# Mixture of experts: the slot map inverted on the chip, rows gathered by the experts and added into the output in memory

**Trace summary.** One profiled execution on the slowest core, in us unless ns is written; L12 is line 12 of the kernel. 1 busy time (PEld: TensorE's weight loads), 2 busy tenths in 40 slices (PEclk: granted clock), 3 DMA queues, 4 the chain that ended last, 5 costly groups with the idle time before them and its releaser, 6 DMA issues. The chain is left out here.

```text
span 2860.5 us, 51481 instructions
## 1 busy us (share of the span) xinstructions
PE 2396.7 (84%) x19475; PEld 2115.3 (74%) x19475; DVE 1863.0 (65%) x5135; ACT 1494.6 (52%) x4431; POOL 523.8 (18%) x393
## 2 busy tenths in 40 slices
PE   7728999999999899999999999999997203999960
PEld 5517888888788888888788888878887203999960
DVE  4556777777777777777777777777775721554523
ACT  1135675666667566666756656675674001444520
POOL 4440011001001100100110010001000243233226
PEclk9858999999999999999999999999998556999985
DMA  8722224324322432432242243224224013223226
GB/s 291 242 82 96 83 82 155 104 82 136 116 89 78 160 104 82 141 111 82 89 153 99 82 146 113 82 89 148 89 89 135 21 64 116 93 95 112 75 89 164
DMA packets 143373, 319.05 MB, mean 112 GB/s; under 512 B 16256, under 2 KB 80040, under 8 KB 143152
## 3 DMA queue, kind: packets, MB, share of 16 engines
q1 hardware_dynamic: 125696, 288.45, 30.2%
q0 software_dynamic: 6144, 16.79, 2.2%
q10 hardware_dynamic: 11312, 10.86, 1.2%
HBM read 275.53 MB, written 40.52 MB: 110 GB/s over the span
## 5 line engine op out<-in xcount | busy, mean ns | idle before, releaser
L853 ACT ACTIVATE arena<-bank,nmx 128x256 f32<-128x256 f32 x1024 | 480.2, 484 | 58.7 <-DVE nmx L1288 57.5
L1044 PE MATMUL bank<-parts 128*128 128x256 f32 x3072 | 416.4, 286 | 25.8 <-DVE parts L1283 25.8
L1044 PEld LDWEIGHTS bank<-parts 128*128 128x128 f32 x3072 | 389.9, 193 | 30.7 <-DVE parts L1283 29.3
L859 ACT ACTIVATE arena<-bank 128x512 f32<-128x512 f32 x456 | 251.4, 598 | 288.4 <-PE bank L1074 288.4
L1297 DVE TENSOR_SCALAR arena<-arena,rrec 128x256 f32<-128x256 f32 x1024 | 326.8, 361 | 18.0
L1288 DVE TENSOR_REDUCE nmx<-bank 128x2 f32<-128x512 f32 x512 | 333.1, 683 | 3.1
L725 POOL TENSOR_TENSOR rstd<-veps,minus_half 128x2 f32<-128x2 f32 (+1 forms) x56 | 42.8, 764 | 1420.7 <-DVE veps L246 1420.7
L1074 PE MATMUL bank<-ident,arena 128*128 128x128 f32 x2048 | 279.7, 280 | 12.7 <-DVE arena L1297 12.7
L1082 PE MATMUL bank<-arena 128*64 128x256 f32 x2048 | 277.5, 391 | 12.7 <-ACT arena L864 12.4
L1065 PEld LDWEIGHTS bank<-parts 64*128 64x128 f32 x3072 | 199.5, 187 | 105.0 <-issue 90.3
L1065 PE MATMUL bank<-parts 64*128 64x256 f32 x3072 | 252.2, 297 | 9.9 <-ACT arena L853 9.9
(11 more groups left out here) (251 smaller groups left out, 3699.2 us busy)
## 6 DMA issues: line engine op xcount, KB each, us to landing
parts<-cut_tiles SPq DMA_DIRECT2D x384, 512.0 KB, 3.5
cut_tiles<-parts SPq DMA_DIRECT2D x24, 512.0 KB, 4.0
ctx_nat<-in_ctx_dram SPq DMA_DIRECT2D x16, 512.0 KB, 4.4
attn<-in_L_ffn_wg_dram SPq DMA_DIRECT2D x7, 1024.0 KB, 4.9
attn<-in_L_ffn_wu_dram SPq DMA_DIRECT2D x7, 1024.0 KB, 7.0
attn<-in_L_ffn_wd_dram SPq DMA_DIRECT2D x7, 1024.0 KB, 5.4
xg<-in_x_dram SPq DMA_DIRECT2D x12, 512.0 KB, 4.7
dispatched<-arena ACTq DMA_DIRECT2D x11, 512.0 KB, 8.6
```

Of the source, the lines that this page charges most:

```text
L853: last = act.activation(probs[N % 2][u][:, t, :], bank[u][:, t * S:(t + 1) * S], ACT.Exp, bias=nmx[:, u, t:t + 1], accum_out=rsum[:, u, t: ...
L859: act.activation(pT[u][:, :, :], bank[2 + u][:, :].rearrange("p (k q) -> p k q", k=BT), ACT.Copy).then_inc(pT_saved, 1)
L1044: last = pe.matmul(b[:, w * S:(w + 1) * S], tile[i][:, w, k, :], src[j][:, k, cols], start=(k == 0 and n == 0), stop=(k == DK - 1 and n == 2))
```

**Starting point.**

| what | before |
|---|---|
| time, median of 3 runs | 2863.96 us (2860.75 to 2865.4) |
| the profiled execution: its time, its span | 2862.24 us, 2860.5 us |
| TensorE busy, VectorE, ScalarE, GpSimd | 84%, 65%, 52%, 18% |
| DMA, 20 to 120 us | busy share 0.74 to 1.00 |
| routing and scatter, 2240 to 2340 us | TensorE busy 22.2 of 100 us, granted clock 0.50 |
| experts, 2500 to 2720 us | TensorE busy 217.4 of 220 us, granted clock 1.00 |
| last block and end, 2760 to 2861 us | TensorE busy 7.6 of 101 us, GpSimd 62.4 |

**Reference program.**

```python
def _L1_ffn_ref(x, router_w, wg, wu, wd):          # E = 8, K = 2, CF = 1.25
    xf = x.reshape(-1, D)                          # N = 4096 rows of 256
    capacity = max(1, int(CF * N / E))             # 640
    probs = jax.nn.softmax(xf @ router_w.T, axis=-1)
    topw, topi = jax.lax.top_k(probs, K)
    topw = topw / (topw.sum(-1, keepdims=True) + 1e-06)
    fe, fw, ft = topi.reshape(-1), topw.reshape(-1), jnp.repeat(jnp.arange(N), K)
    order = jnp.lexsort((-fw, fe))
    se, sw, st = (fe[order], fw[order], ft[order])
    ...
    keep = rank < capacity
    pos = jnp.where(keep, rank, capacity)
    disp = jnp.zeros((E, capacity + 1, D), x.dtype).at[se, pos].set(xf[st])[:, :capacity]
    g = jnp.einsum('ecd,edf->ecf', disp, wg)
    u = jnp.einsum('ecd,edf->ecf', disp, wu)
    eo = jnp.einsum('ecf,efd->ecd', jax.nn.silu(g) * u, wd)
    gathered = eo[se, jnp.minimum(pos, capacity - 1)]
    contrib = gathered * (sw * keep.astype(x.dtype))[:, None]
    return jnp.zeros_like(xf).at[st].add(contrib).reshape(B, L, D)

x = x + _L1_ffn_ref(_layernorm(x), L1_ffn_router_w, L1_ffn_wg, L1_ffn_wu, L1_ffn_wd)
```

**Change tried.**

`dispatched`, `expert_out` and the copy of x3 in memory are gone, and with them the zero fill, the scatter of the normed rows and the last block. Group by group the third block now stores x3 straight into the output and its normed rows into `x3_normed_rows`. The routing block turns the map from token to slot into one from slot to token and one from slot to weight, by products with one-hot matrices that add up in PSUM (slot = 128 * block + row; 64 products with 3 x 40 columns). 48 products with one column find, for each expert, a token that it doesn't take, for slots that stay empty. Each expert gathers its 5 tiles of rows by indirect DMA, ScalarE and VectorE scale its 5 result tiles by their slots' weights, and GpSimd adds each into the output by an indirect DMA with add, one at a time. The loop over the experts is unrolled.

```diff
-                act.wait_ge(zero_tile, 1)
-                act.wait_ge(row_loaded, 16)
-                for i in range(ZERO_DMAS):
-                    n = min(ZERO_ROWS, TRASH - i * ZERO_ROWS)
-                    act.dma_start(disp[i * ZERO_ROWS:i * ZERO_ROWS + n, :].rearrange("(p r) d -> p (r d)", p=P),
-                                  zero_rows[:, 0:n * D // P]).then_inc(zeroed, 16)
...
-                    sp.dma_start(x3_tiles[:, GT * g:GT * (g + 1), :], z[:, :, :]).then_inc(x3_stored, 16)
+                    sp.dma_start(out_tiles[:, GT * g:GT * (g + 1), :], z[:, :, :]).then_inc(x3_stored, 16)
+
+                def store_x3n(g):
+                    sp.wait_ge(x3_normed, g + 1)
+                    sp.dma_start(x3n_tiles[:, GT * g:GT * (g + 1), :], ctx_nat[:, :, :]).then_inc(x3n_stored, 16)
...
-                pool.wait_ge(slots_ready, 4)
-                for t in range(NT):
-                    for slot in (slot1, slot2):
-                        pool.indirect_dma_start(disp[:, :], bass.IndirectOffsetOnAxis(ap=slot[:, t:t + 1], axis=0),
-                                                attn[:, t * D:(t + 1) * D], None).then_inc(scattered, 16)
-                pool.wait_ge(scattered, 16 * 2 * NT)
...
+                for n in range(SPARES):
+                    e, k = divmod(n, SPARE_T)
+                    pe.wait_ge(place_ready, n + 1)
+                    pe.matmul(bank[6][:, e:e + 1], at_row[n % RING_A], token_f[:, k:k + 1], start=(n == 0),
+                              stop=(n == SPARES - 1), skip_group_check=True).then_inc(inverted, 1)
+                for n in range(PLACED):
+                    at = SPARES + n
+                    pe.wait_ge(place_ready, at + 1)
+                    pe.matmul(bank[7][:, 0:3 * BLOCKS], at_row[at % RING_A], at_block[:, n].rearrange("p w b -> p (w b)"),
+                              start=(n == 0), stop=(n == PLACED - 1)).then_inc(inverted, 1)
...
+                def row(at):
+                    nonlocal rows
+                    if rows >= RING_A:
+                        dve.wait_ge(inverted, rows - RING_A + 1)
+                    dve.tensor_scalar(at_row[rows % RING_A], iota_row, at, None, ALU.is_equal).then_inc(place_ready, 1)
+                    rows += 1
+                for e in range(E):
+                    for k in range(SPARE_T):
+                        row(spare_rank[:, k, e:e + 1])
...
+                hot = at_block[:, :, 2, :]
+                link(dve.tensor_tensor(hot, iota_row[:, 0:BLOCKS].unsqueeze(1).to_broadcast([P, PLACED, BLOCKS]),
+                                       block_of.unsqueeze(2).to_broadcast([P, PLACED, BLOCKS]), ALU.is_equal))
+                for c in range(2):
+                    mine = slice(c * NT, (c + 1) * NT)
+                    dve.tensor_tensor(at_block[:, mine, 0, :], hot[:, mine, :],
+                                      token_f.unsqueeze(2).to_broadcast([P, NT, BLOCKS]), ALU.mult)
+                    dve.tensor_tensor(at_block[:, mine, 1, :], hot[:, mine, :],
+                                      top_w[:, c, :].unsqueeze(2).to_broadcast([P, NT, BLOCKS]), ALU.mult)
+                for n in range(PLACED):
+                    row(place[:, n:n + 1])
...
             @block.gpsimd
             def _(pool):
+                def gather(e):
+                    for t in range(ET):
+                        n = e * ET + t
+                        pool.indirect_dma_start(x_e[:, t, :], None, x3n_dram[:, :],
+                                                bass.IndirectOffsetOnAxis(ap=slot_token[:, n:n + 1], axis=0)).then_inc(x_in_e, 16)
+
+                def scatter(e):
+                    for t in range(ET):
+                        n = e * ET + t
+                        if n:
+                            pool.wait_ge(eo_added, 16 * n)
+                        pool.wait_ge(eo_saved[t], e + 1)
+                        pool.indirect_dma_start(out_rows, bass.IndirectOffsetOnAxis(ap=slot_token[:, n:n + 1], axis=0),
+                                                eo_tile[t], None, compute_op=ALU.add).then_inc(eo_added, 16)
+
+                def cut_next(e):
                     for j in (1, 3):
...
+                    pool.wait_ge(turned_e, e + 2)
+                    if e + 2 < E:
+                        gather(e + 2)
+                    pool.wait_ge(down_loaded, 16 * (e + 1))
+                    pool.wait_ge(down_done, ET * (e + 1))
...
+                gather(0)
+                pool.wait_ge(turned_e, 1)
+                gather(1)
+                for e in range(E - 1):
+                    cut_next(e)
+                    scatter(e)
+                scatter(E - 1)
+                pool.wait_ge(eo_added, 16 * ET * E)
...
-                        act.activation(eo_tile[t], bank[DOWN[t]][:, 0:D], ACT.Copy).then_inc(eo_saved, 1)
+                        act.activation(eo_tile[t], bank[DOWN[t]][:, 0:D], ACT.Copy,
+                                       scale=slot_weight[:, e * ET + t:e * ET + t + 1]).then_inc(eo_saved[t], 1)
...
-            @block.gpsimd
-            def _(pool):
-                for t in range(NT):
-                    if t >= RING:
-                        pool.wait_ge(added, t - RING + 1)
-                    for c, gath in enumerate((gath1, gath2)):
-                        pool.indirect_dma_start(picked[c][t % RING], None, eo[:, :],
-                                                bass.IndirectOffsetOnAxis(ap=gath[:, t:t + 1], axis=0)
-                                                ).then_inc(gathered[t % RING], 16)
```

More of the change, by code:

```diff
@@ L132, in build @@
         rrec = sb("rrec", [P, 2, BT])
[L133 to L137, removed]
+        slot_token = sb("slot_token", [P, BLOCKS], U32)
+        slot_weight = sb("slot_weight", [P, BLOCKS])
         def carve(tensor, sizes):
@@ L191, in build @@
         ctx_tiles = ctx_in.rearrange("b s d -> (b s) d").rearrange("(t p) d -> p t d", p=P)
[L192 to L195, removed]
+        x3n_tiles = x3n_dram.rearrange("(t p) d -> p t d", p=P)
+        out_rows = out.rearrange("b s d -> (b s) d")
+        out_tiles = out_rows.rearrange("(t p) d -> p t d", p=P)
         def kd(w):
@@ L626, in build @@
         x3T_saved = sem("x3T_saved")
-        x3_saved = sem("x3_saved")
+        x3n_stored = sem("x3n_stored")
         logits_done = sem("logits_done")
@@ L702, in _ @@
                             store_x3(g - 1)
+                        if g and r == 8:
+                            store_x3n(g - 1)
                         if r == 12 and g < G - 1:
@@ L708, in _ @@
                             if g:
-                                sp.wait_ge(x3_saved, g)
+                                sp.wait_ge(x3n_stored, 16 * g)
                                 sp.wait_ge(x3_turned, 2 * g)
@@ L715, in _ @@
                 store_x3(G - 1)
+                store_x3n(G - 1)
                 sp.wait_ge(x3_stored, 16 * G)
+                sp.wait_ge(x3n_stored, 16 * G)
             @block.gpsimd
@@ L790, in _ @@
                 power(every)
-                save_x3(G - 1)
             @block.scalar
@@ L1587, in build @@
         pre_done = sem("pre_done")
+        place_ready = sem("place_ready")
+        inverted = sem("inverted")
         slots_ready = sem("slots_ready")
-        scattered = sem("scattered")
         expert_cut = carve(parts, [2 * DK * NFE * P] * 2 + [NFE * D] * 2 + [DK * CAP] * 2 + [NFE * CAP] * 2)
@@ L1612, in build @@
         thr_q, sel_q, trial_q, below_q, part_q, flag_q, *step_q = (xg2[:, 600 + i:601 + i] for i in range(8))
+        iota_i = xg2[:, 640:640 + P].bitcast(INT)
+        iota_row = xg2[:, 768:768 + P]
+        place, block_of = (xg2[:, 896 + 64 * i:960 + 64 * i] for i in two)
+        by_c = lambda v: v.rearrange("p (c t) -> p c t", c=2)
+        SPARE_T = (CAP + P) // P
+        spare = xg2[:, 608:608 + E]
+        spare_rank = tmp[:, 0:SPARE_T, :]
+        PLACED = 2 * NT
+        SPARES = E * SPARE_T
+        RING_A = 8
+        at_row = [arena[:, 5120 + r * P:5120 + (r + 1) * P] for r in range(RING_A)]
+        at_block = attn[:, 0:PLACED * 3 * BLOCKS].rearrange("p (n w b) -> p n w b", n=PLACED, w=3)
+        by_slot = attn[:, PLACED * 3 * BLOCKS:PLACED * 3 * BLOCKS + BLOCKS]
         TURNED = NT * E // P
@@ L1634, in build @@
         TINY = 2.0 ** -126
+        ROUND = 1.5 * 2.0 ** 23
         COUNTS = 1 + len(DOUBLINGS) + HALVINGS
@@ L1641, in _ @@
                 pool.iota(token_i[:, :], [[P, NT]], base=0, channel_multiplier=1).then_inc(iota_set, 1)
+                pool.iota(iota_i, [[1, P]], base=0, channel_multiplier=0).then_inc(iota_set, 1)
                 for j, (_, hi, lo) in enumerate(first):
@@ L1699, in link @@
                     dve.wait_ge(r_own, steps[0])
-                dve.wait_ge(iota_set, 2)
+                dve.wait_ge(iota_set, 3)
+                dve.tensor_copy(iota_row, iota_i)
                 dve.tensor_copy(iota_e, expert_i[:, :, :])
@@ L1806, in _ @@
```

(144 more changed lines are left out.)

25 lines of the change are left out of this document (3 added, 22 removed).

**Predicted.** The prediction took the kernel up to the routing as bound by TensorE, which it also saw busy throughout the experts. Its terms summed as 2864 - 8 - 78 - 82 + 63 + 8 = 2767 us, range 2735 to 2825.

**Outcome.** Faster: a run takes 4.2% less time than it did.

| what | before | after |
|---|---|---|
| time, median | 2864.68 us (4 runs, 2860.75 to 2866.39) | 2743.40 us (4 runs, 2740.58 to 2748.33) |
| ratio after to before, 95% interval | | 0.958 (0.9563 to 0.9598) |
| the profiled execution: its time, its span | 2862.24 us, 2860.5 us | 2740.58 us, 2738.8 us |
| TensorE busy, VectorE, ScalarE, GpSimd | 84%, 65%, 52%, 18% | 89%, 68%, 54%, 18% |

What follows compares the result with a forecast made beforehand.

Steps and rivals of the forecast that it cites:

- the inversion: Routing: 112 one-hot rows on VectorE with a float32 product each, bound by TensorE's products, plus tables and sums; +63 us.
- The zero fill: Start: its twelve issues on ScalarE stand ahead of the first tanh, for which TensorE waits 8.0 us; -8 us.
- The scatter between routing and experts: Last slot number to first expert's transposes: 92.7 us, mostly 64 scatters, replaced by barrier and five gathers, about 14; -78 us.
- The tail: After the last expert tile: 92 us of gathering and adding become some 10 as scatters with add follow down products; -82 us.
- The adds in the experts: Each expert: five chained scatters with add, 4 to 5 us each, just fit GpSimd's 24 us idle; +8 us spill.
- The way to a slower kernel that the prediction named: Experts: an add takes about 8.5 us, seven experts each held up 18 to 20; about 2890 us, chance of slower 0.07.
- the price of one with 120 columns: Routing: a float32 product with 120 columns costs 0.75 us at half clock, interpolated between 8 columns (0.45) and 256 (1.1).
- The tables and sums of VectorE, 8 net: Routing: VectorE's tables and sums between the one-hot products add 8 us net, within the +63.

**Why the prediction was right, and which term was mis-sized.**

The prediction said 2767 us, 97 less; it is 2743, 121 less. Its mechanism holds; its price for the inversion does not.

The main cause of the outcome is the end of two stretches in which GpSimd alone issued 64 indirect DMAs, 1.27 and 1.25 us apart, while TensorE had nothing to do: 80.6 us less between the last slot number and the first expert's transposes, and 78.7 us less behind the last expert tile. The kernel before with half of these DMAs left out took 2782.4 us, 80 less, and lost 43 us in the one stretch and 39 in the other. Since GpSimd waited for nothing between two scatters, and for 0.9 us in all of the 64 gathers, it is the issues that set both and not the transfers. The changed kernel with only its output side undone took 2819.5 us: of the gain 43 us belong to the input side and the zero fill, and 76 to the output side.

- The zero fill. Predicted -8 from TensorE's wait for a tanh behind twelve issues of ScalarE; in the profiled pair the first block ended 9.4 us earlier, and 8.5 of it arrived at the routing. That the number came out is in part luck. In the traces of the other three kernels without the zero fill (output side undone, each tile added twice, fewer spare products) TensorE waits for no such tanh either, but its first long products took 2.08 us for four records in place of 1.13, and the second block began at 116.1 to 118.1 us, where before it was 117.9. What the term is worth in an execution thus lies between nothing and 9 us; the zero fill was not taken out by itself, and why the first products are fast or slow is open.
- The scatter between routing and experts. Predicted 92.7 us, replaced by 14 for a barrier, five gathers and their landing: -78. It is 12.4 in place of 93.0, -80.6. Right.
- The tail. Predicted 92 us, replaced by some 10: -82. It is 14.1 in place of 92.8, -78.7: five adds of 4.1 us each follow the down product, whose tiles come every 2.9 us, so the chain falls behind it. The overlap is as predicted, 3 us too good.
- The adds in the experts. Predicted that an add takes 4 to 5 us and that five just fit in GpSimd's 24 idle us, with 8 us for spill. An add takes 4.0 us, the first of each of six experts 6.3 to 7.7, and the spill is 0.4 us in all eight experts. Two things that the forecast left out nearly cancel: the five gathers of the next expert take 6.2 us more of GpSimd's time, and GpSimd also idled 6.3 us in each expert before, where it waited for the down product. How near the edge it is shows the kernel that adds each tile twice: 2866.8 us, with TensorE held 78 us by GpSimd's weight cuts. The way to a slower kernel that the prediction named, a longer chain of adds, exists; the chain is not that long.
- The inversion. Predicted +63, measured +45.0; this is the mis-sized term, and with the 8 us of spill it is nearly the whole difference. That the products are on the path and that TensorE sets their pace was right, and so was the price of one with one column: 0.45 us were counted, and 48 took 20.6 us at the half clock, 0.43 each. The fault was the price of one with 120 columns, 0.75 us by a straight line from 8 up to 256 columns. At the half clock it took 0.43 too: in both rows the matmul records start 0.213 us apart, two to a product. The weight loads are busy as long as the products in both (6.00 of 6.00 us with one column, 3.55 and 3.55 at the start of the map), so that a product with few columns seems to cost its weight load; that is argued from the records, and no run separated the two. The clock rose 5.8 us into the map's products, and from there one took 0.22 us; TensorE set the pace still, as VectorE's first ten rows come 0.20 us apart and the later ones wait for a free buffer. So the 64 products took 17.7 us on the path; of the 20.6 us of the 48, 17.8 are on it, as VectorE, ahead by its free buffers, ran its sums beside the last 3. Together that is 35.5, where 55 were counted as the middle of 70 at the half clock and 40 at the full. An estimate from these figures: of the 34 us between 70 and 35.5 the price of the 120-column products makes 21, the clock 10 and the overlap with VectorE most of the rest. The tables and sums of VectorE, 8 net, are about 9.5.

On the issues of GpSimd the Trainium skill bears, in "Perfetto Trace Analysis", section "What 'DMA-bound' means": an issuing engine whose track is solid with DMA slices is itself the bound, and the slice is the making of descriptors, not the moving of data. The trace agrees: slices of 0.96 us, 0.30 us between them, and the rows land 2.4 us after the issue. The same skill, in "DMA: Bandwidth & Descriptors", section "Anatomy of one DMA — SWDGE (gpsimd) path", fits a DMA issued by GpSimd by 2.0 us plus its bytes at 436 GB/s; for 128 KB that is 2.3 us, an estimate from the page. The plain scatter's 2.4 us agrees. The plain gathers of the last block, with a median of 4.2 at a DMA share of about 0.75, do not, and the add, with a median of 3.8 from issue to landing, is 1.4 us above the scatter.

**What to carry to other kernels.**

A stretch in which one engine issues small indirect DMAs is priced by their number times the distance of two issues, and is best moved under another engine's work rather than made faster; before that, sum up the issuing engine's work for one round of the loop that is to hide it, with the latency of every issue that has to wait for the one before. Here that sum was 40 us of 44.5 and cost nothing; with 20 us more it took the whole gain back.

The price of a small float32 product isn't found on a straight line between other widths: here one with 1 column and one with 120 both cost 0.43 us at the half clock. Look for a row of the same width, or give the term a range. And when one engine feeds another through a few buffers, take the price from the engine that sets the pace: VectorE's 48 rows in 17.8 us are not the price of TensorE's 48 products.

What is left in this kernel: 40 of the 48 spare products, whose absence made the kernel 14.8 us faster and the routing 17.2 us shorter; they matter only where an expert's slots stay empty.

**What the runs showed of the hardware.**

- An indirect DMA with add occupies GpSimd 1.55 us for 128 rows of 1 KB, one without 0.96. Its landing took 3.0 to 7.4 us, median 3.8. In the first six experts the first add is the slow one, 6.3 to 7.7 us to the next issue against 4.0, and a load of 1 MB of weights is issued at that moment (2467.01, with the add at 2467.13); the last two experts, without such a load, have 4.0 and 4.1 for the first too (2689.86 to 2693.85). That the load is the cause was not run by itself.
- TensorE's granted clock stayed at 0.50 (1.2 GHz) through 20.6 us in which it was busy with one-column float32 products without a gap, and rose to 1.00 (2.4 GHz) 5.8 us into a row of 120-column ones that began after 10.5 us of idle time.
- A float32 product with fresh weights took 0.43 us at the half clock with 1 column and with 120; with 120 it took 0.22 us at the full clock.
